# Scaling the next batch's keys on VectorE instead of GpSimd in a fused attention and feed-forward kernel

### Which function is being tuned?

```python
x = x + xattn(layernorm(x), ctx, ...)     # 16 heads of 16 features
x = x + ffn(layernorm(x), ...)
# in xattn:
q, k, v = heads(x1 @ Wq.T), heads(x2 @ Wk.T), heads(x2 @ Wv.T)
q = layernorm_head(q, ln_g, ln_b) * SCALE
k = layernorm_head(k, ln_g, ln_b)
out = softmax(q @ k.T) @ v                # per head
return out @ Wp.T + bp
```

### Which lines change?

The five products on the keys leave GpSimd's list, where they ran as soon as the reciprocal deviations were there, and go into VectorE's list, between the split of the third group's maxima and the stacking. The sum over each head of the fourth product, which VectorE formed at the start of the stacking, is formed at the end of the scaling. The semaphores that joined GpSimd and VectorE there go. The helpers of all engines are also cut into smaller calls (one per half, tile or unit in place of a range), which leaves the order of each engine's list as it was; some counts are raised per tile in place of per half.

```diff
 # VectorE
-            def scale_first_keys():
-                steps = Steps(dve, key_products, 0)
+            def scale_keys(b):
+                steps = Steps(dve, key_products, KEY_PRODUCTS * b)
                 g, bb = (aux_sb[:, a:a + D].unsqueeze(1).broadcast_to([P, 2 * H, D]) for a in (AUX_G, AUX_B))
                 gsc, bsc = (gs[:, n, :].unsqueeze(1).broadcast_to([P, 2 * H, D]) for n in range(2))
                 steps.then(dve.tensor_tensor(kh, kh, spread(qst[:, 2, QH:QH + KH], KH), ALU.mult))
                 steps.then(dve.tensor_tensor(kh, kh, g, ALU.mult))
                 steps.then(dve.tensor_tensor(kh, kh, bb, ALU.add))
                 steps.then(dve.tensor_tensor(kth, kh, bsc, ALU.mult))
                 dve.tensor_tensor(kh, kh, gsc, ALU.mult)
                 dve.tensor_reduce(kc_sb[:, :], kth, AX_X, ALU.add).then_inc(key_sums, 1)
...
             def stack_keys(b):
-                steps = Steps(dve, k_steps, K_STEPS * (b - 1))
-                dve.wait_ge(k_products, b)
-                steps.then(dve.tensor_reduce(kc_sb[:, :], kth, AX_X, ALU.add))
-                dve.wait_ge(k_scaled, b)
+                dve.wait_ge(key_sums, b + 1)
                 for j, place, key, const in key_parts():
...
                 split_maxima(m + 2)
                 if new_keys:
+                    scale_keys(b)
                     stack_keys(b)
                 divide(t, 2)
 # GpSimd
-            def scale_keys(b, deviations_ready, count):
...
-                pool.wait_ge(deviations_ready, count)
-                steps.then(pool.tensor_tensor(kh, kh, deviations, ALU.mult))
-                steps.then(pool.tensor_tensor(kh, kh, g, ALU.mult))
-                steps.then(pool.tensor_tensor(kh, kh, bb, ALU.add))
-                pool.tensor_tensor(kth, kh, bsc, ALU.mult).then_inc(k_products, 1)
-                pool.wait_ge(k_products, b)
-                pool.tensor_tensor(kh, kh, gsc, ALU.mult).then_inc(k_scaled, 1)
...
                     rstd(1, t - 1, mv2_ready, rs2_ready, p2_steps)
-                if prepare and par == 1:
-                    scale_keys(b, q_steps, Q_STEPS * (t + 2))
                 if prepare:
                     with_bias(t + 1, 1 - par, b + 1)
```

More of the change, by code:

```diff
@@ L331, in transpose_tiles, with project_rows @@
                 last.then_inc(done, 1)
[L333 to L338, removed]
-                last.then_inc(done, 1)
[L341 to L348, removed]
+            def project_rows(src, weight, j, done, home=ps_w):
+                for kc in range(KC):
+                    last = pe.matmul(home[:, j // 2, C * (j % 2):C * (j % 2) + C], src[:, kc, P * j:P * j + P],
+                                     w[:, kc, weight, :], start=(kc == 0), stop=(kc == KC - 1))
+                last.then_inc(done, 1)
@@ new lines, in project_parts @@
+            def project_parts(high, low, w_high, w_low, j, done):
+                tile, rows_ = ps_w[:, j // 2, C * (j % 2):C * (j % 2) + C], slice(P * j, P * j + P)
+                for kc in range(KC):
+                    pe.matmul(tile, high[:, kc, rows_], w_high[:, kc, :], start=(kc == 0), stop=False)
+                    pe.matmul(tile, high[:, kc, rows_], w_low[:, kc, :], start=False, stop=False)
+                    last = pe.matmul(tile, low[:, kc, rows_], w_high[:, kc, :], start=False, stop=(kc == KC - 1))
@@ L349, in project_parts, with x1_transposed @@
                 last.then_inc(done, 1)
-            def x1_transposed(t):
+            def x1_transposed(t, hf):
                 pe.wait_ge(xn1_ready, t + 1)
-                for hf in range(2):
-                    free(hf)
[L355 to L361, removed]
+                free(hf)
+                transpose_tiles(xn, hf, x1t_ready)
+                reader[hf] = [(x1t_copied, 2 * t + hf + 1)]
@@ L362, in queries, with q_transposed @@
+            def queries(t, j):
+                hf = j // 2
+                if j % 2 == 0:
+                    pe.wait_ge(x1t_copied, 2 * (t + 1))
+                    free(hf)
+                project_rows(x1t, WQ, j, q_ready)
                 reader[hf] = [(q_squared, 2 * t + hf + 1)]
-            def q_transposed(t):
+            def q_transposed(t, hf):
                 if t == 0:
                     pe.wait_ge(kf_copied, 1)
[L367 to L371, removed]
@@ L373, in keys @@
-            def keys(b):
-                pe.wait_ge(cx_in, 16 * (b + 1))
[L376 to L383, removed]
+                free(hf)
@@ new lines, in q_transposed, with keys @@
+                pe.wait_ge(qn_ready, 2 * (t + 1))
+                transpose_tiles(qn, hf, qt_ready)
+                reader[hf] = [(ql_ready, 2 * t + hf + 1)]
+            def keys(b, ch):
+                pe.wait_ge(cx_in, 16 * (b + 1))
+                free(ch)
+                for kc in range(KC):
+                    last = pe.matmul(ps_w[:, ch, :], cx[:, kc, P * ch:P * ch + P],
+                                     w[:, kc, WK:WV + 1, :].rearrange("p a b -> p (a b)"),
+                                     start=(kc == 0), stop=(kc == KC - 1))
+                last.then_inc(kp_ready, 1)
+                reader[ch] = [(v_copied, b + 1)]
@@ L400, in first_values @@
                 last.then_inc(v0_ready, 1)
[L402 to L417, removed]
@@ L419, in score_units, with keys_transposed @@
-            def score_units(t, b, par, gr, first, last):
-                m = GROUPS * t + gr
[L422 to L438, removed]
+            def keys_transposed(b, n):
+                if n in (0, 4):
+                    pe.wait_ge(ks_ready, 2 * b + 1 + n // 4)
+                if b > 0:
+                    free(n % 2)
+                elif n == 4:
+                    pe.wait_ge(kt_copied, 1)
+                for h in range(4):
+                    source = ks[:, 2 * n + h // 2, h % 2, :] if n < 4 else ksr[:, h, :]
+                    done = pe.transpose(key_bank(b, n)[0:ROWS, P * h:P * h + P], source, ident)
+                done.then_inc(kt_ready, 1)
+                if b > 0:
+                    reader[n % 2] = [(kt_copied, 5 * b + n + 1)]
@@ new lines, in score_unit @@
+            def score_unit(t, b, par, gr, u):
+                m = GROUPS * t + gr
+                if u == 0:
+                    wait(pe, ct_copied, m)
+                    if gr < 2:
+                        pe.wait_ge(stacked[gr], stackings(t))
+                        if t == 0:
+                            pe.wait_ge(stacked_pool[gr], 32)
+                    if gr == 0:
+                        pe.wait_ge(kt_copied, 5 * (t // 2 + 1))
+                        if t == 0:
+                            pe.wait_ge(ones_placed, 32)
+                if u >= 2:
+                    pe.wait_ge(b_read, UNITS * m + u - 1)
+                j, g = u // 2, 2 * gr + u % 2
+                pe.matmul(ps_b[:, u % 2, 0:2 * M].rearrange("p (a m) -> p a m", a=2),
+                          xq[0:ROW_MAX, par, g, P * j:P * j + P], kb[0:ROW_MAX, t // 2 % 2, g, :, 0:M],
+                          start=True, stop=True).then_inc(b_ready, 1)
@@ L444, in maxima_transposed, with attend @@
                 last.then_inc(ct_ready, 1)
[L446 to L463, removed]
+            def attend(t, par, n):
+                gr, k = n // 5, n % 5
+                if k in (0, 2):
+                    pe.wait_ge(max_placed[k // 2], 16 * (GROUPS * t + gr + 1))
+                wait(pe, e_ready, EXPS * t + ((-1, 0, -2)[n] if n < 3 else n - 2))
+                if k < 4:
+                    h = 4 * gr + k
+                    done = pe.matmul(ps_a[:, n % 3, :], kb[0:ROWS, t // 2 % 2, h // 2, h % 2, 0:M0],
+                                     xq[0:ROWS, par, h // 2, :], start=True, stop=True)
+                else:
+                    for g in (2 * gr, 2 * gr + 1):
+                        done = pe.matmul(ps_a[:, n % 3, :], kr[0:ROWS, t // 2 % 2, g, :], xq[0:ROWS, par, g, :],
+                                         start=(g == 2 * gr), stop=(g == 2 * gr + 1))
+                done.then_inc(a_ready, 1)
             def weigh_values(t, par, gr):
@@ L483, in values_transposed, with o_transposed, out_projection, x2_transposed @@
                 last.then_inc(on_t_ready, 1)
-            def o_transposed(t):
+            def o_transposed(t, hf):
                 pe.wait_ge(on_ready, GROUPS * (t + 1))
[L487 to L492, removed]
-                free(hf)
-                if t == 0 and hf == 0:
+                free(hf)
+                transpose_tiles(on, hf, ot_ready)
+                reader[hf] = [(ot_split, 2 * t + hf + 1)]
+            def out_projection(t, j):
+                hf = j // 2
+                if j % 2 == 0:
+                    free(hf)
+                if t == 0 and j == 0:
                     pe.wait_ge(w_split, 2)
                 pe.wait_ge(ot_split, 2 * (t + 1))
-                project_parts(ot, qh, wp_high, wp_low, hf, y_ready)
+                project_parts(ot, qh, wp_high, wp_low, j, y_ready)
```

(253 more changed lines are left out.)

226 lines of the change are left out of this document (128 added, 98 removed).

### What did one profiled run look like?

How to read it: one execution, slowest core, us unless ns; L and a number is a source line. 1 busy time by engine, 2 the same in 40 slices (tenths; PEclk the granted TensorE clock), 3 DMA queues, 4 the chain that set the end, 5 groups by cost and what they waited for, 6 DMA issues and landing times.

```text
span 491.0 us, 6413 instructions
## 1 busy us (share of the span) xinstructions
PE 412.8 (84%) x2096; PEld 267.7 (55%) x2096; DVE 325.8 (66%) x918; ACT 285.1 (58%) x550; POOL 122.4 (25%) x157
## 2 busy tenths in 40 slices
PE   3377878997789999997889999996899999979856
PEld 2253543465366756574465656573457646646645
DVE  5963384559986685569975785479976775664152
ACT  3535443538585687448574687448483777376452
POOL 5064001004532303214432303215422304111220
PEclk9875896899999999999999999999999999999979
DMA  7150123000501132110501141111401150100011
GB/s 230 41 128 3 45 48 84 14 25 22 129 3 45 45 72 61 57 46 6 125 2 46 44 98 34 58 44 33 101 1 44 46 125 6 45 3 3 1 43 43
DMA packets 17076, 25.18 MB, mean 51 GB/s; under 512 B 2420, under 2 KB 9588, under 8 KB 17044
## 3 DMA queue, kind: packets, MB, share of 16 engines
q1 hardware_dynamic: 14724, 18.75, 15.7%
q0 software_dynamic: 1232, 4.20, 2.6%
q10 hardware_dynamic: 1088, 1.84, 1.1%
HBM read 7.40 MB, written 4.19 MB: 24 GB/s over the span
## 4 chain that ended last, share of the span: by engine, by line
PE 58%; DVE 19%; ACT 16%; DMA 3%; issue 3%; SPq 0%; POOL 0%; DVEq 0%; POOLq 0%; ACTq 0%
PE ps_w L337 8%; PE ps_b L436 8%; PE ps_o L474 6%; PE ps_o L471 5%; ACT e L794 5%; PE ps_a L457 4%; DVE nmax L1174 3%; PE ps_w L346 3%; PE ps_w L511 3%; PE ps_w L330 3%; PE ps_a L461 3%; PE ps_w L348 3%; PE ps_w L347 3%; DVE xr L1215 2%; PE ps_w L379 2%
## 5 line engine op out<-in xcount | busy, mean ns | idle before, releaser
L1174 DVE TENSOR_REDUCE nmax<-ps_b 128x2 f32<-128x308 f32 x256 | 110.2, 472 | 47.4 <-PE ps_b L436 43.7
L436 PE MATMUL ps_b<-kb,xq 98*128 98x308 f32 x256 | 84.0, 390 | 16.8 <-DVE nmax L1174 13.2
L794 ACT ACTIVATE e<-ps_a 128x512 f32<-128x512 f32 x160 | 85.0, 613 | 17.8 <-PE ps_a L461 12.2
L436 PEld LDWEIGHTS ps_b<-kb,xq 98*128 98x128 f32 x256 | 47.7, 199 | 56.6 <-DVE nmax L1174 38.4
L457 PE MATMUL ps_a<-xq,kb 102*128 102x512 f32 x128 | 47.8, 455 | 14.7 <-ACT e L794 9.8
L798 ACT ACTIVATE osb<-ps_o 128x512 f32<-128x512 f32 x32 | 19.2, 599 | 51.9 <-PE ps_o L474 51.9
L1413 POOL TENSOR_TENSOR qh<-xd,ot 128x1024 fp32r<-128x1024 f32 x7 | 16.5, 2360 | 95.9 <-ACT ot L842 76.8
L1368 POOL TENSOR_TENSOR nm<-mv,minus_one 128x4 f32<-128x4 f32 x16 | 3.2, 197 | 148.5 <-DVE mv L1030 148.5
L1190 DVE RECIPROCAL rl<-ps_o 128x16 f32<-128x16 f32 x32 | 8.2, 256 | 47.4 <-PE ps_o L482 47.4
L457 PEld LDWEIGHTS ps_a<-xq,kb 102*128 102x128 f32 x128 | 23.1, 194 | 29.3 <-ACT e L794 19.8
L471 PE MATMUL ps_o<-e,vr 128*128 128x512 f32 x64 | 36.4, 652 | 0.9 <-ACT e L794 0.9
(11 more groups left out here) (212 smaller groups left out, 870.3 us busy)
## 6 DMA issues: line engine op xcount, KB each, us to landing
xq<-qh SPq DMA_DIRECT2D x60, 128.0 KB, 2.4
x_in<-x SPq DMA_DIRECT2D x9, 512.0 KB, 3.5
xq<-ql SPq DMA_DIRECT2D x32, 128.0 KB, 2.4
out<-rt POOLq DMA_DIRECT2D x7, 512.0 KB, 3.4
w<-weights ACTq DMA_DIRECT2D x1, 1024.0 KB, 7.0
xq<-ct SPq DMA_DIRECT2D x64, 8.0 KB
w<-weights ACTq DMA_DIRECT2D x3, 256.0 KB, 5.6
cx<-context SPq DMA_DIRECT2D x4, 154.0 KB, 2.7
```

The lines of the kernel that those rows point to most:

```text
L436: pe.matmul(ps_b[:, u % 2, 0:2 * M].rearrange("p (a m) -> p a m", a=2), xq[0:ROW_MAX, par, g, P * j:P * j + P], kb[0:ROW_MAX, t // 2 % 2, ...
L794: nc.scalar.activation(e[:, n % 10, :], ps_a[:, n % 3, :], ACT.Exp).then_inc(e_ready, 1)
L1174: dve.tensor_reduce(nmax[:, u // 2, 2 * (u % 2):2 * (u % 2) + 2], ps_b[:, u % 2, 0:2 * M].rearrange("p (a m) -> p a m", a=2), AX_X, ALU.ma ...
```

### How long did it take before?

| what | value |
|---|---|
| median of three runs (lowest to highest) | 491.8 us (491.51 to 493.22) |
| the profiled execution: its time, its span | 492.85 us, 491.0 us |
| PE busy | 412.8 us, 84% of the span |
| VectorE (DVE) busy | 325.8 us, 66% |
| ScalarE (ACT) busy | 285.1 us, 58% |
| GpSimd (POOL) busy | 122.4 us, 25% |
| chain of waits that ended last | PE 58%, DVE 19%, ACT 16%, DMA 3%, POOL 0% |

### What was predicted before the run?

PE was busiest, but VectorE paced the odd rounds' stretch from query scaling to split. About 3.9 us returned per odd round, less 3.5 us of products and the copies' wait, made PE 3.4 us later over three: 495.2 us, range 488 to 497.

### What happened to the run time?

Slower: a run takes 0.7% more time than it did.

The changed kernel is slower. Run beside the kernel before, 20 times each, it took 497.74 us (median, 493.67 to 502.23) against 494.2 us (490.68 to 499.12). The ratio is 1.007, with a 95% interval of 1.0043 to 1.0097; it leaves out the longest executions, in which the clock was lowest. The profiled execution of the changed kernel took 493.67 us, with a span of 491.9 us. It is the shortest of the 20; where the longer ones lost their time was not recorded.

The account below looks back on a forecast made before the run.

Parts of the forecast that it names:

- two terms: In odd rounds: copies wait for GpSimd's 2.36 us subtraction, first half ending near 138.9; PE starts 1.1 us later.
- the level: Forecast time of the whole changed kernel: 495.2 us, given as 495 us, range 488 to 497.
- taking the five products away: Odd rounds, query products to end of the split: about 3.9 us returned to the chain of waits in each of three.
- the query products: Two VectorE products, together 2.16 us in the odd round beside GpSimd, 1.29 us in the even one with GpSimd idle.
- the five products on VectorE: Right behind the split in odd rounds: 5 x 0.692 us, 3.5 us with nothing for handovers.
- GpSimd's subtraction: Takes 2.36 us; would begin near 133.0, as the scaling ends, and fall on the stacking copies ahead of the first transposes.
- The stall: Stacking copies in odd rounds wait for GpSimd's 2.36 us subtraction, so the first half ends near 138.9.
- the stacking, put 0.3 us earlier than before: VectorE's key stacking in odd rounds would start about 0.3 us earlier, behind the split and the five products.
- PE's later start: PE starts transposing the first half of the stacks 1.1 us later in odd rounds, 3.4 us over three.
- The two rivals: Explanations of the loss tested afterwards: smaller calls with extra semaphore counts; GpSimd's subtraction holding up the first stacking copy 1.4 to 1.5 us.

Follow-up runs that it names:

- Run 20: Not a run number, part of "Run 20 times": changed kernel beside the kernel before, 20 times each, 497.74 us against 494.2 us, ratio 1.007.

### Why was the prediction right in its direction and wrong in two terms and the level?

The main cause of the measured outcome is PE's clock. In each odd round of the changed kernel PE waits 4.7 us for the key stacks, where it waited 0.4 us before (and that for ScalarE), and its granted clock falls late in that wait or just behind it: to 0.71, 0.73 and 0.57 of the full 2.4 GHz over the stretch from the key transposes to the next scores, which in the profiled execution takes 1.0, 1.0 and 1.9 us longer, 3.9 us in all. The measured difference of the medians is 3.5 us (497.74 less 494.2). With 38 extra transposes put into that wait, their results overwritten, and nothing else changed, the clock stayed at 1.00 and the kernel took 0.9991 of the time before (0.9948 to 1.0035), against 1.007 (1.0043 to 1.0097) without them.

- The forecast said that VectorE operations with both inputs in SBUF stretch beside GpSimd, and that taking the five products away returns 3.9 us to each odd round. Right, measured 4.1 us (14.5 to 10.4 us from the query products to the end of the split). Its example, the query products, holds 0.9 us of that; most lies in two later VectorE rows on the feed-forward's inputs, 6.71 us before and 2.83 us after, one of them beside a GpSimd addition that the products had held back. With the products left out altogether the kernel took 0.979 of the time before, so this stretch was on the path.
- It put the five products on VectorE at 3.5 us. Right: 3.6 us with the handovers.
- It expected GpSimd's subtraction to move with the rest and fall on the copies that stack the keys, and the copies to wait for it. Right in kind: it starts as the products end, and the first copy takes 1.66 us in place of 0.22. The Trainium skill, SBUF — State Buffer, section "SBUF: two separate sides", says that VectorE and GpSimd share one pair of ports under an exclusive lock, held for the whole instruction, and that VectorE needs it for two SBUF inputs or in a 2-port mode. The trace agrees: the copy ends (131.62) just after the subtraction (131.54), while the sum over each head, with one input, took its usual 0.68 us beside it.
- From this it had PE start on the first half of the stacks 1.1 us later in each round. This step failed. The stall was put at about 2.4 us, all of the subtraction, and is 1.4 us, since the first part of it passes beside the sum over each head. And the stacking, put 0.3 us earlier than before (the forecast's own terms, 3.9 less 3.5, give 0.4), began 0.6 us earlier (13.83 against 14.39 us after the query products). So the first half is late by 0.9 us, which it had in hand, and PE starts at the same distance as before, 18.93 against 18.92 us. With these sizes in the forecast's own terms the change should then have made no difference.
- The forecast left out the clock, and this term is the loss. It weighed when PE would start, and not that PE, done with its other work 4 us earlier, would stand idle until then. The Trainium skill, TensorE: Matmul & The Clock Gate, section "What's actually happening", says that a gate passes all or half of the array's clock pulses by how busy PE has been. The trace agrees: behind 4.7 us without work the granted clock is 0.57 to 0.73, and the key transposes take 421 ns at the median, where they took 273 ns. The forecast 3.4 us over three rounds and the measured 3.5 us are near each other by accident: one wrong term, PE's later start, stood where the missing one belonged.
- The forecast was 495.2 us, at most 497. The level was taken from three executions of the kernel before (median 491.8 us). Run 20 times beside the changed kernel, the same kernel before took 494.2 us, from 490.68 to 499.12. The difference went on a base that lay 2.4 us low, and a range that ended 2 us above the forecast had no room for it.

The two rivals are out as causes of the loss. The smaller calls with the scaling left on GpSimd took 1.0013 of the time before (0.9977 to 1.0049). The collision of the first copy with the subtraction costs 1.4 to 1.5 us a round, but it only uses up the gain: with the subtraction put off until the stacks were done, the transposes started 1.45 us earlier and the kernel took 0.9952 of the time before (0.9913 to 0.9990), 1.2% less than the changed kernel. The earlier start accounts for some 0.9%. The collision also lengthens the wait behind which the clock falls, from 3.3 to 4.7 us; whether a shorter wait spares any of the clock is not shown.

### What carries over to other kernels?

When work moves between engines, do not only ask whether PE starts its next step later: ask how long it stands idle before it, since a gain ahead of a wait makes the wait longer, and the work behind it may run at half the clock. A GpSimd instruction that is on no chain of waits can hold up VectorE for nearly its whole length (in the kernel before, a VectorE subtraction of 0.22 us took 2.32 us beside a GpSimd one of 2.36 us); when everything ahead of it gets faster, look up where it lands now. And put a forecast in microseconds on a base with a spread of its own.

### What did the runs show of the hardware that was not expected?

A VectorE sum with one input took 0.68 us beside a GpSimd subtraction, its usual time, while a plain copy of 128x128 elements, also with one input, waited for that subtraction (1.66 to 1.70 us against 0.22). So one input is no protection for a copy.

The time of the changed kernel goes with PE's mean granted clock: over its executions a mean of 0.951 went with 493.67 us and one of 0.931 with 499.37 us. In the kernel before it does so less, 0.955 with 492.79 us and 0.948 with 491.38 us, and one run suggests why. With the smaller calls but the scaling left on GpSimd, the clock fell to 0.91 over the 18.93 us ahead of the key transposes in each odd round, where VectorE sets the pace, and this stretch took no longer than at 1.00 (18.92 us).

After waits of the same 4.7 us the clock fell by different amounts (0.71, 0.73 and 0.57 in the stretch behind them). With GpSimd's subtraction put off, it fell after waits of 3.3 us too, at once in two rounds of the one execution that was profiled, the longest of ten, and later in the third. With 38 transposes in the wait it stayed at 1.00.
